# Weight groups two steps later, three weight splits inside the first expert stage, and spare matmuls in the sorted steps of the first attention

## The chip, the cores and the metric

The kernel runs on one core of a Trainium2 chip. The metric is the device time of one execution in microseconds (us), and the median over several executions is compared. Besides the DMA queues five engines work side by side, each through its own list in order: TensorE (PE), VectorE (DVE), ScalarE (ACT), GpSimd (POOL) and SyncE (SP). They wait for each other through semaphores.

## The reference

Four blocks follow one another on eight sequences of 512 tokens with 128 features. Each is added to its input and works on a layer norm of it. Shapes and scales are left out here.

```python
x = x + attn_a(layernorm(x), w_q, w_k, w_v1, w_v2)   # one head, causal
x = x + ffn(layernorm(x), Wg, W1, W2, W3)            # 8 experts, the top 2 per token
x = x + attn_b(layernorm(x), Q, K, V, W)             # 16 heads, causal
x = x + ffn(layernorm(x), Wg, W1, W2, W3)            # the same expert weights again

def ffn(x):
    s, idx = top_k(x @ Wg.T, 2)
    h = silu(x @ W1[e].T) * (x @ W2[e].T)
    return sum over the two chosen experts e of s_e * (h @ W3[e].T)
```

## The kernel before

Float products are made of halves: a value is split into a high half (ScalarE, a copy) and a low half (VectorE, the difference), and TensorE multiplies high by high, high by low and low by high. TensorE writes into PSUM banks. In the first attention three of them form a ring, a_ring: each use of the ring is a key, and a key may be written when the key three places earlier has been read out (ring_free).

The first attention, attention_a, runs in steps s from -1 to 10. Step s computes the attention scores of sequence s, the product with the values of sequence s-1, the output of sequence s-2, and the routing of sequence s-3 to its experts. Steps 3 to 10 are thus the sorted steps, with routing in them. Every engine has its own body(s), written out by hand, and that order is the order of its list.

Routing one sequence is a chain over all engines. VectorE takes moments, GpSimd takes a power (a_r_m_rstd, L375), VectorE makes the shift (L381), ScalarE normalises (a_r_rows, L388), TensorE transposes (L564), ScalarE copies (a_r_xn_t), TensorE makes the expert scores (L579), VectorE takes them over (L588), ranks them and places each token (the last line of it is L657, a_r_slot). GpSimd then issues eight indirect DMAs (L669) that scatter the rows to x_sorted. GpSimd's list for step s is: the power for sequence s-2, six scatters of sequence s-3, the norm of sequence s+3, a small copy (L555), two more scatters.

The expert weights are transposed meanwhile in 18 groups, three in each of steps 3 to 8: group(s, j) gives the number. A group is four transposes on TensorE (L891), a copy on ScalarE and a difference on VectorE (L329, L335 with the names w). The raw W3 takes the place of the raw W1 and is loaded by SyncE when group 5 has been transposed; after it on the same queue come the raw Q, K, V and W of the second attention (L831 to L836). The raw W is permuted on VectorE in step 9 (L1132), and transposed in step 10 (L898). The raw Q, K and V are split without a transpose: ScalarE makes the high half (L982) and VectorE the low half (L1074), 1024 columns each, at the end of step 9 and in step 10.

The expert stage, experts, has NT = 71 tiles of 128 rows. In its loop step s TensorE transposes tile s into the one turn_bank (L1216), makes gate and up of tile s-1 (L81 to L83), the down product of tile s-4 (L1250, L1252), and transposes the hidden rows of tile s-2 (L1238). ScalarE copies the turned tile (L1275), applies silu (L1280) and copies the turned hidden rows (L1285); VectorE sets the destinations (L1299), makes the low half of the tile (L1303), the hidden rows (L1309), the sum (L1315) and the low half of the hidden rows (L1321). TensorE may turn tile s only when the low half of tile s-1 has been made, since there is one turn_bank.

Of the kernel before, what the change touches and what calls it, by code (L numbers as in the profile page):

```python
# [4 lines left out]
F32 = mybir.dt.float32  # L5
F32R = mybir.dt.float32r
BF16 = mybir.dt.bfloat16
ALU = mybir.AluOpType
# [3 lines left out]
P = 128  # L12
# [37 lines left out]
def live(b):  # L50

    return not isinstance(b, int) or 0 <= b < NB
# [676 lines left out]
def attention_a(nc, g, pl, ins):  # L729
# [3 lines left out]
    NG, PER = 18, 3  # L733
# [3 lines left out]
    def group(s, j):  # L737

        return PER * (s - 3) + j if s >= 3 and 0 <= PER * (s - 3) + j < NG else None
# [14 lines left out]
    with ExitStack() as ctx:  # L754
# [35 lines left out]
        b_in = [sem(f"b_in{i}") for i in range(4)]  # L790
        b_hi_done = sem("b_hi_done")
        b_lo_done = sem("b_lo_done")
# [21 lines left out]
        def direct(i):  # L814

            hi, lo = (part[:].rearrange("p (h q) -> p h q", h=NH) for part in (g.b_q, g.b_k, g.b_v)[i])
            return qkv_raw[i].rearrange("p q h -> p h q"), (1.0 / 128, 1.0, 1.0)[i], hi, lo

# [4 lines left out]
        def _(sp):  # L823
# [10 lines left out]
            for i, w in enumerate((Q, K, V)):  # L834
                sp.dma_start(qkv_raw[i], w.rearrange("q d h -> d q h")).then_inc(b_in[i], 16)
            sp.dma_start(qkv_raw[3], W).then_inc(b_in[3], 16)  # L836
# [30 lines left out]
        def _(pe):  # L867
# [63 lines left out]

            def body(s):
# [18 lines left out]
                if live(s - 3):  # L951
                    route_score(nc, pe, g, rt, rg, s - 3)
# [9 lines left out]
                if live(s):  # L962
                    pe.wait_ge(sc.exp_done, s * QT + QT)
# [10 lines left out]
        def _(act):  # L974
# [3 lines left out]

            def direct_hi(i):
                raw, scale, hi, lo = direct(i)  # L980
                act.wait_ge(b_in[i], 16)
                nc.scalar.activation(hi, raw, ACT.Copy, scale=scale).then_inc(b_hi_done, 1)  # L982

            def body(s):
# [39 lines left out]
                if s == NB + 1:  # L1024
                    direct_hi(0)
                    direct_hi(1)
                if s == NB + 2:
                    direct_hi(2)
# [6 lines left out]
        def _(dve):  # L1035
# [35 lines left out]
            def direct_lo(i):  # L1071
                raw, scale, hi, lo = direct(i)
                dve.wait_ge(b_hi_done, i + 1)
                nc.vector.scalar_tensor_tensor(lo, raw, scale, hi.bitcast(F32), ALU.mult,  # L1074
                                               ALU.subtract).then_inc(b_lo_done, 1)

            def body(s):
# [10 lines left out]
                if s == NB + 2:  # L1088
                    direct_lo(1)
# [33 lines left out]
                if s == NB + 2:  # L1123
                    direct_lo(2)
# [705 lines left out]
```

## Time and profile before

| what | us |
|---|---|
| median of three runs | 1431.07 (1427.03 to 1431.91) |
| the profiled execution, its own time | 1429.52 |
| its span, first to last instruction | 1427.7 |
| first attention, to the end of the last scatter | 0 to 171.8 |
| first expert stage, first to last transposed tile | 180.2 to 332.9 |

The span is the part of the time that the trace shows; some 2 us lie outside it. Stretches are given in us from the start of the span. The change touches the first 345 us; what comes later has the same instructions in the same order. Of the whole span TensorE is busy 83%, VectorE 77%, ScalarE 67% and GpSimd 53%.

### The profile page before, as it was taken

The numbers are of one execution on the slowest core, as the hardware profiler recorded it, in microseconds if no ns is written. First come the engines' busy times: TensorE is split into PE (matmuls) and PEld (weight loads), VectorE is DVE, ScalarE is ACT, GpSimd is POOL, SyncE is SP. The second block draws the span as 40 slices with busy tenths as digits, with TensorE's granted clock in tenths as the row PEclk, the third lists the DMA queues.
The fourth block names the chain that finished last, engine by engine and source line by source line (L and its number), as shares of the span: only waits on it lengthen the run. The fifth ranks groups of instructions, "written<-read, shape, count | busy, mean of one in ns | idle before, by whom it ended". The sixth has DMA issues, their size and how long they took to land. (4 is left out here: it accounts for less than half of the span.)

```text
span 1427.7 us, 28006 instructions
## 1 busy us (share of the span) xinstructions
PE 1186.7 (83%) x7865; PEld 1018.1 (71%) x7865; DVE 1096.9 (77%) x2819; ACT 949.7 (67%) x2522; POOL 763.1 (53%) x949
## 2 busy tenths in 40 slices
PE   4887299995599989889989989899899895399991
PEld 3776189994477777777777777777777774299991
DVE  4998467774388888888888888888888885377873
ACT  3666244442388888888888888888888885144440
POOL 2266624443255655665765855765765656244443
PEclk9988589998699999999999999999999998599996
DMA  9991122221465555655565555655566551122216
GB/s 281 350 126 53 38 61 60 62 61 30 103 136 129 123 131 133 141 133 122 131 155 128 127 131 133 145 130 124 131 138 137 131 125 38 33 62 62 61 50 183
DMA packets 122658, 165.15 MB, mean 116 GB/s; under 512 B 40164, under 2 KB 84079, under 8 KB 122512
## 3 DMA queue, kind: packets, MB, share of 16 engines
q1 hardware_dynamic: 109648, 144.34, 42.8%
q0 software_dynamic: 8640, 16.93, 3.9%
q10 hardware_dynamic: 4224, 2.10, 0.5%
q8 instruction: 71, 1.16, 0.3%
q14 instruction: 75, 0.61, 0.1%
HBM read 26.59 MB, written 36.96 MB: 45 GB/s over the span
## 5 line engine op out<-in xcount | busy, mean ns | idle before, releaser
L1504 POOL TENSOR_TENSOR b_probs<-b_probs,b_recip 128x128 f32<-128x128 f32 (+3 forms) x512 | 352.7, 719 | 299.5 <-DVE b_recip L1737 299.5
L335 DVE TENSOR_TENSOR b_pt_lo<-b_ring,b_pt_hi 128x512 fp32r<-128x512 f32 (+1 forms) x384 | 229.6, 598 | 105.9 <-ACT b_pt_hi L329 103.7
L460 ACT ACTIVATE b_probs<-b_s_bank,b_neg_max 128x256 f32<-128x256 f32 (+3 forms) x512 | 266.9, 532 | 48.2 <-DVE b_neg_max L452 48.2
L1342 POOL DMA_INDIRECT y_rows<-f_y_sb,f_dest x142 | 139.2, 980 | 191.8 <-DVE f_y_sb L1315 186.5
L452 DVE TENSOR_REDUCE b_neg_max<-b_s_bank 128x1 f32<-128x256 f32 (+3 forms) x512 | 218.9, 477 | 11.5 <-PE b_s_bank L444 11.5
L1552 PE MATMUL b_s_bank<-b_stack 128*128 128x256 f32 (+3 forms) x1024 | 209.4, 340 | 13.1 <-DMA b_stack<-b_qk 7.3
L329 ACT ACTIVATE b_pt_hi<-b_ring 128x512 fp32r<-128x512 f32 (+1 forms) x384 | 205.1, 535 | 13.5 <-PE b_ring L400 10.4
L400 PE MATMUL b_ring<-ident,b_probs 128*128 128x128 f32 x1280 | 190.6, 281 | 16.6 <-DVE b_qk L335 15.3
L469 PE MATMUL b_pv_bank<-b_pt_hi,b_v 128*128 128x512 f32 (+3 forms) x512 | 160.6, 325 | 47.9 <-DVE b_pt_lo L335 47.8
L1285 ACT ACTIVATE f_hid_hi<-f_hid_bank 128x384 fp32r<-128x384 f32 x142 | 69.9, 492 | 158.0 <-PE f_hid_bank L1238 158.0
L400 PEld LDWEIGHTS b_ring<-ident,b_probs 128*128 128x128 f32 x1280 | 140.6, 141 | 45.1 <-DVE b_qk L335 24.5
L1552 PEld LDWEIGHTS b_s_bank<-b_stack 128*128 128x128 f32 x1024 | 140.2, 192 | 23.9 <-ACT b_probs L460 10.0
L469 PE MATMUL b_pv_bank<-b_pt_lo,b_v 128*128 128x512 f32 (+3 forms) x512 | 145.6, 322 | 0.0
L469 PEld LDWEIGHTS b_pv_bank<-b_pt_hi,b_v 128*128 128x128 f32 x512 | 96.2, 188 | 66.7 <-DVE b_pt_lo L335 58.7
L1321 DVE TENSOR_TENSOR f_hid_lo<-f_hid_bank,f_hid_hi 128x384 fp32r<-128x384 f32 x142 | 79.2, 558 | 59.5 <-ACT f_hid_hi L1285 59.3
L1250 PE MATMUL f_y_bank<-w,f_hid_hi 128*128 x426 | 115.8, 340 | 4.0 <-DVE f_y_sb L1315 2.9
L460 ACT ACTIVATION_READ_ACCUMULATOR b_probs<-b_s_bank,b_neg_max 128x1 f32 x512 | 107.6, 210 | 0.0
L469 PEld LDWEIGHTS b_pv_bank<-b_pt_lo,b_v 128*128 128x128 f32 x512 | 96.3, 188 | 7.7
L329 ACT ACTIVATE b_qk<-b_ring 128x512 fp32r<-128x512 f32 x128 | 73.0, 594 | 37.1 <-DMA b_stack<-b_qk 23.6
L1250 PEld LDWEIGHTS f_y_bank<-w,f_hid_hi 128*128 128x128 f32 x426 | 79.9, 188 | 24.6 <-issue 19.4
L1252 PE MATMUL f_y_bank<-w,f_hid_lo 128*128 x426 | 94.9, 223 | 0.0
L1743 DVE TENSOR_TENSOR b_y<-b_pv_bank,b_y 64x512 f32<-64x512 f32 x128 | 87.4, 683 | 4.2 <-ACT b_y L1664 2.2
(305 smaller groups left out, 2957.7 us busy)
## 6 DMA issues: line engine op xcount, KB each, us to landing
b_stack<-b_qk SPq DMA_DIRECT2D x128, 384.0 KB, 5.0
b_stack<-b_qk SPq DMA_DIRECT2D x128, 256.0 KB, 4.9
x_sorted<-a_blank SPq DMA_DIRECT2D x64, 260.0 KB, 4.7
b_stack<-b_qk SPq DMA_DIRECT2D x128, 128.0 KB, 5.0
f_xs<-x_sorted SPq DMA_DIRECT2D x142, 65.0 KB, 1.8
b_yc<-y_rows SPq DMA_DIRECT2D x16, 256.0 KB, 4.2
f_yc<-y_rows SPq DMA_DIRECT2D x16, 256.0 KB, 5.1
y_rows<-f_y_sb,f_dest POOLq DMA_INDIRECT x142
```

Of the source, the lines that this page charges most:

```text
L329: nc.scalar.activation(dst, src(rg.of(key)), ACT.Copy).then_inc(rg.hi_done, 1)
L335: nc.vector.tensor_tensor(dst, src(rg.of(key)), hi.bitcast(F32), ALU.subtract).then_inc(rg.lo_done, 1)
L400: last = nc.tensor.transpose(rg.of(keys[k])[:, to:to + P], probs[:, P_AT[i] + j * P:P_AT[i] + j * P + P], ident[:])
L452: nc.vector.tensor_reduce(sc.neg_max[:, i:i + 1], s_tile(sc, i), AX.X, ALU.max, negate=True).then_inc(sc.max_done, 1)
L460: nc.scalar.activation(probs[:, P_AT[i]:P_AT[i] + (i + 1) * P], s_tile(sc, i), ACT.Exp, bias=sc.neg_max[:, i:i + 1], accum_out=sums[:, i:i ...
L469: last = nc.tensor.matmul(pv_bank[:, j * P:T], v_at(j), pt[part][:, PT_AT[j]:PT_AT[j] + T - j * P], start=(j == 0 and part == 0), stop=(j ...
L1250: nc.tensor.matmul(y_bank[:, 0:2 * P], hi[:, c * P:c * P + P], w3[:, bass.ds(at, 2 * P)], start=c == 0, stop=False)
L1252: last = nc.tensor.matmul(y_bank[:, 0:P], lo[:, c * P:c * P + P], w3[:, bass.ds(at, P)], start=False, stop=c == HC - 1)
L1342: nc.gpsimd.indirect_dma_start(out=g.y_rows, out_offset=bass.IndirectOffsetOnAxis(dest[:, i:i + 1], 0), in_=y_sb[i % NY][:], in_offset=Non ...
L1504: nc.gpsimd.tensor_tensor(part, part, recip[:, i:i + 1].to_broadcast([P, (i + 1) * P]), ALU.mult).then_inc(probs_done, 1)
L1552: nc.tensor.matmul(s_tile(sc, i), stack[u % 2][:, 0, i * P:i * P + P], stack[u % 2][:, part, 0:(i + 1) * P], start=(i == S_GROUPS[group][0 ...
L1743: nc.vector.tensor_tensor(y[row:row + KD, :], pv_bank[0:KD, :], y[row:row + KD, :], ALU.add).then_inc(y_done, 1)
```

## The change

Four things are changed.

- Weight groups start in step 5 instead of step 3 (SINCE): they run in steps 5 to 10. The load of W3, which waits for group 5, and the loads of Q, K, V and W behind it move with them.
- The three splits of Q, K and V leave steps 9 and 10 and go into the first expert stage, at the end of its loop steps 20, 35 and 50: ScalarE makes the high half, VectorE waits for it and makes the low half.
- TensorE gets spare(key): four plain matmuls of the identity with itself into a ring bank that is written over right after. It is called ahead of the expert scores in steps 3 to 10, and ahead of the transposes of the probabilities in steps 3 to 7: eight such matmuls in steps 3 to 7, four in steps 8 to 10.
- The semaphores of the loads of Q, K, V and W live until the expert stage ends, which is therefore built inside the same scope.

```diff
-    NG, PER = 18, 3
+    NG, PER, SINCE = 18, 3, 5
...
-        return PER * (s - 3) + j if s >= 3 and 0 <= PER * (s - 3) + j < NG else None
+        return PER * (s - SINCE) + j if s >= SINCE and PER * (s - SINCE) + j < NG else None
...
+            def spare(key):
+                ring_free(pe, rg, key)
+                for _ in range(4):
+                    nc.tensor.matmul(rg.of(key)[:, 0:P], g.ident[:], g.ident[:], start=True, stop=True)
...
                 if live(s - 3):
+                    spare(("scores", s - 3))
                     route_score(nc, pe, g, rt, rg, s - 3)
...
                 if live(s):
+                    if s >= 3:
+                        spare(turns(s)[0])
                     pe.wait_ge(sc.exp_done, s * QT + QT)
...
-                if s == NB + 1:
-                    direct_hi(0)
-                    direct_hi(1)
-                if s == NB + 2:
-                    direct_hi(2)
...
-                if s == NB + 2:
-                    direct_lo(1)
...
-                if s == NB + 2:
-                    direct_lo(2)
...
-                    direct_lo(0)
...
+    SPLIT_AT = {20: 0, 35: 1, 50: 2}
...
+                if out is None and s in SPLIT_AT:
+                    raw, scale, hi, lo = direct(SPLIT_AT[s])
+                    act.wait_ge(g.b_in[SPLIT_AT[s]], 16)
+                    nc.scalar.activation(hi, raw, ACT.Copy, scale=scale).then_inc(b_hi_done, 1)
...
+                if out is None and s in SPLIT_AT:
+                    raw, scale, hi, lo = direct(SPLIT_AT[s])
+                    dve.wait_ge(b_hi_done, SPLIT_AT[s] + 1)
+                    nc.vector.scalar_tensor_tensor(lo, raw, scale, hi.bitcast(F32), ALU.mult,
+                                                   ALU.subtract).then_inc(b_lo_done, 1)
```

TensorE's list at the end of step 3, before and then now (a_r_taken are the chosen experts, f_raw the raw weights, a_probs the probabilities):

```order
L624 MATMUL a_ring<-a_r_taken,ones_bf 128x16
L624 MATMUL a_ring<-a_r_taken,ones_bf 128x8
L891 MATMUL a_ring<-ident,f_raw 128x128 x8
L400 MATMUL a_ring<-ident,a_probs 128x128 x10
L874 MATMUL a_s_bank<-a_k_twice_hi,a_q_stack 128x256
```

```order
L624 MATMUL a_ring<-a_r_taken,ones_bf 128x16
L624 MATMUL a_ring<-a_r_taken,ones_bf 128x8
L927 MATMUL a_ring<-ident 128x128 x4
L400 MATMUL a_ring<-ident,a_probs 128x128 x10
L866 MATMUL a_s_bank<-a_k_twice_hi,a_q_stack 128x256
```

The eight weight transposes have left this step, and a spare group (L927) stands ahead of the transposes of the probabilities.

TensorE's list in the middle of step 3, around the expert scores (L579), now:

```order
L469 MATMUL a_pv_bank<-a_pt_hi,a_v 128x128
L469 MATMUL a_pv_bank<-a_pt_lo,a_v 128x128
L927 MATMUL a_ring<-ident 128x128 x4
L579 MATMUL a_ring<-wg,a_r_xn_t 128x8 x4
L81 MATMUL a_ring<-xn_hi,a_wq_hi 128x512
```

A second spare group stands between the product with the values and the expert scores, which followed each other directly before.

VectorE's list from the placing of sequence 6 (step 9) to the scores of sequence 7 (step 10), before and then now (wb are the weights of the second attention, w here is W3):

```order
L657 TENSOR_REDUCE a_r_slot<-a_r_of_place 128x8
L1132 TENSOR_SCALAR a_probs<-w_raw 128x1024
L1074 SCALAR_TENSOR_TENSOR wb_q_lo<-q_raw,wb_q_hi 128x1024
L335 TENSOR_TENSOR wb_w_lo<-a_ring,wb_w_hi 128x512 x2
L381 SCALAR_TENSOR_TENSOR a_r_m_shift<-a_r_m_mv,a_r_m_rstd 128x4
L1074 SCALAR_TENSOR_TENSOR wb_k_lo<-k_raw,wb_k_hi 128x1024
L588 COPY a_r_scores<-a_ring 128x32
```

```order
L657 TENSOR_REDUCE a_r_slot<-a_r_of_place 128x8
L335 TENSOR_TENSOR w<-a_ring,w 128x4x128 x2
L1112 TENSOR_SCALAR a_probs<-w_raw 128x1024
L335 TENSOR_TENSOR wb_w_lo<-a_ring,wb_w_hi 128x512 x2
L381 SCALAR_TENSOR_TENSOR a_r_m_shift<-a_r_m_mv,a_r_m_rstd 128x4
L335 TENSOR_TENSOR w<-a_ring,w 128x4x128
L588 COPY a_r_scores<-a_ring 128x32
```

Two W3 groups stand ahead of the permuted W now, and a third where the split of K stood.

VectorE's list at the end of loop step 20 of the first expert stage, now:

```order
L1308 TENSOR_REDUCE f_y_sb<-f_y_bank 128x128
L1314 TENSOR_TENSOR f_hid_lo<-f_hid_bank,f_hid_hi 128x384
L1319 SCALAR_TENSOR_TENSOR wb_q_lo<-q_raw,wb_q_hi 128x1024
L1292 COPY_PREDICATED f_dest<-f_p_valid,f_xs 128x1
L1296 TENSOR_TENSOR f_xs_lo<-f_turn_bank,f_xs_hi 128x128
```

The split of Q stands between two tiles, ahead of the low half of the next tile (f_xs_lo); before, f_dest followed f_hid_lo directly.

## Rows read from the trace of the kernel before

**Rows 1.** Stretches: length; PE, PEld, DVE, ACT, POOL busy; granted clock; DMA share; GB/s.

```profile
80.00:90.00 10.00, 9.70 (x66) 8.76 (x65) 9.52 (x33) 7.04 (x18) 7.60 (x8) 0.83 0.92 211
...
150.00:160.00 10.00, 3.29 (x17) 2.71 (x17) 6.05 (x16) 4.37 (x7) 8.31 (x8) 0.50 0.12 40
...
190.00:200.00 10.00, 9.93 (x75) 9.40 (x75) 7.58 (x23) 4.90 (x15) 3.96 (x4) 1.00 0.23 61
```

**Rows 2.** Order of time, step 4: start us, duration us, engine, line, out<-in.

```profile
72.35 0.68 DVE L335 TENSOR_TENSOR w_lo<-a_ring,w_hi 128x512 fp32r<-128x512 f32 x1
...
73.31 1.01 PE L579 MATMUL a_ring<-wg,a_r_xn_t 128*128 128x8 f32 x8
...
74.93 0.18 DVE L588 COPY a_r_scores<-a_ring 128x32 f32<-128x32 f32 x1
```

**Rows 3.** Order of time, a plain f32 matmul at the end of the first attention.

```profile
163.41 1.65 PE L716 MATMUL a_ring<-a_r_spread,ones 128*128 128x384 f32 x2 [6.01 <-DVE a_r_spread L706]
```

**Rows 4.** Order of time, GpSimd from step 7 on (in brackets the idle time before).

```profile
125.06 1.03 POOL L669 DMA_INDIRECT x_sorted<-a_r_rows,a_r_slot  x1 [0.98 <-DVE a_r_slot L657]
...
136.45 1.03 POOL L669 DMA_INDIRECT x_sorted<-a_r_rows,a_r_slot  x1 [0.20 <-issue]
...
147.10 1.85 POOL L375 TENSOR_TENSOR a_r_m_rstd<-a_r_m_veps,minus_half 128x4 f32<-128x4 f32 x1
...
150.49 1.79 POOL L669 DMA_INDIRECT x_sorted<-a_r_rows,a_r_slot  x1 [0.30 <-issue]
...
157.35 1.62 POOL L555 COPY a_r_rows<-dest 128x8 int32<-128x8 int32 x1
...
161.69 0.96 POOL L669 DMA_INDIRECT x_sorted<-a_r_rows,a_r_slot  x1 [0.30 <-issue]
...
170.82 0.95 POOL L669 DMA_INDIRECT x_sorted<-a_r_rows,a_r_slot  x1 [0.30 <-issue]
```

**Rows 5.** Order of time, the routing chain in steps 8 to 10.

```profile
131.55 0.19 DVE L588 COPY a_r_scores<-a_ring 128x32 f32<-128x32 f32 x1 [0.21 <-PE a_ring L579]
...
140.17 1.87 PE L579 MATMUL a_ring<-wg,a_r_xn_t 128*128 128x8 f32 x8 [0.75 <-ACT a_r_xn_t L329]
...
145.10 0.21 DVE L657 TENSOR_REDUCE a_r_slot<-a_r_of_place 128x8 int32<-128x64 f32 x1
145.22 1.01 DVE L1132 TENSOR_SCALAR a_probs<-w_raw 128x1024 f32<-128x1024 f32 x1
...
148.93 0.69 DVE L335 TENSOR_TENSOR wb_w_lo<-a_ring,wb_w_hi 128x512 fp32r<-128x512 f32 x1 [0.16 <-ACT wb_w_hi L329]
...
157.08 1.88 DVE L1074 SCALAR_TENSOR_TENSOR wb_v_lo<-v_raw,wb_v_hi 128x1024 fp32r<-128x1024 f32 x1
...
159.56 0.21 DVE L657 TENSOR_REDUCE a_r_slot<-a_r_of_place 128x8 int32<-128x64 f32 x1
```

**Rows 6.** Order of time: a split's high half, and one step of the expert stage.

```profile
153.71 1.92 ACT L982 ACTIVATE wb_v_hi<-v_raw 128x1024 fp32r<-128x1024 f32 x1
...
237.94 0.28 DVE L1303 TENSOR_TENSOR f_xs_lo<-f_turn_bank,f_xs_hi 128x128 fp32r<-128x128 f32 x1
...
238.72 0.27 PE L1216 MATMUL f_turn_bank<-ident,f_xs 128*128 128x128 f32 x1
...
238.92 0.49 ACT L1285 ACTIVATE f_hid_hi<-f_hid_bank 128x384 fp32r<-128x384 f32 x1 [1.04 <-PE f_hid_bank L1238]
```

**Rows 7.** Line L1216 in the first expert stage: durations in ns, first and last start.

```profile
L1216 PE MATMUL f_turn_bank<-ident,f_xs x71: 272/273/475, 180.2 to 332.6; 128*128 128x128 f32 x71
```

**Rows 8.** Stretches of 2 us in step 5 and at the expert stage's start.

```profile
92.00:94.00 2.00, 0.74 (x7) 0.63 (x6) 1.87 (x7) 1.93 (x5) 1.68 (x3) 1.00 0.76 70
94.00:96.00 2.00, 1.05 (x9) 0.93 (x9) 1.97 (x5) 0.00 (x0) 1.62 (x2) 0.54 0.90 96
...
184.00:186.00 2.00, 2.00 (x9) 1.93 (x9) 1.20 (x4) 0.69 (x3) 0.00 (x0) 0.50 0.24 62
186.00:188.00 2.00, 1.88 (x13) 1.65 (x11) 1.42 (x5) 1.31 (x4) 0.00 (x0) 0.92 0.27 67
```

More of the change, by code:

```diff
@@ L789, in attention_a @@
         n_xn_done = sem("n_xn_done")
-        b_in = [sem(f"b_in{i}") for i in range(4)]
-        b_hi_done = sem("b_hi_done")
-        b_lo_done = sem("b_lo_done")
         perm_done = sem("perm_done")
@@ L812, in perm_group @@
                     [by_tile(part[:, i * 4 * P:(i + 1) * 4 * P]) for part in g.b_w])
-        def direct(i):
-            hi, lo = (part[:].rearrange("p (h q) -> p h q", h=NH) for part in (g.b_q, g.b_k, g.b_v)[i])
-            return qkv_raw[i].rearrange("p q h -> p h q"), (1.0 / 128, 1.0, 1.0)[i], hi, lo
         in_tiles = lambda count: lambda bank: bank[:, 0:count * P].rearrange("p (k w) -> p k w", w=P)
@@ L834, in _ @@
             for i, w in enumerate((Q, K, V)):
-                sp.dma_start(qkv_raw[i], w.rearrange("q d h -> d q h")).then_inc(b_in[i], 16)
-            sp.dma_start(qkv_raw[3], W).then_inc(b_in[3], 16)
+                sp.dma_start(qkv_raw[i], w.rearrange("q d h -> d q h")).then_inc(g.b_in[i], 16)
+            sp.dma_start(qkv_raw[3], W).then_inc(g.b_in[3], 16)
             for i in range(2):
@@ L977, in weights_hi @@
                 split_hi(nc, act, rg, ("w", i), parts[0], in_tiles(len(tiles)))
[L979 to L982, printed above, removed]
             def body(s):
@@ L1069, in weights_lo @@
                     nc.vector.memset(w3_raw.rearrange("p (e h) -> p e h", e=NE)[:, :, EH:HW], 0.0).then_inc(padded, 1)
[L1071 to L1075, printed above, removed]
             def body(s):
@@ L1130, in body @@
                 if s == NB + 1:
-                    dve.wait_ge(b_in[3], 16)
+                    dve.wait_ge(g.b_in[3], 16)
                     nc.vector.tensor_scalar(w_perm.rearrange("p (h v) -> p h v", h=NH),
@@ L1186, in experts, with direct @@
             stored = sem("stored")
+        if out is None:
+            b_hi_done = sem("b_hi_done")
+            b_lo_done = sem("b_lo_done")
+        def direct(i):
+            hi, lo = (part[:].rearrange("p (h q) -> p h q", h=NH) for part in (g.b_q, g.b_k, g.b_v)[i])
+            return g.qkv_raw[i][:].rearrange("p q h -> p h q"), (1.0 / 128, 1.0, 1.0)[i], hi, lo
         block = ctx.enter_context(nc.Block())
@@ L1800, in build @@
                 g.f_in = [loaded(f"f_in{i}") for i in range(4)]
+                g.b_in = [loaded(f"b_in{i}") for i in range(4)]
                 prepare(nc, g, ins)
                 attention_a(nc, g, pl, ins)
-            experts(nc, g, "f1", pl)
+                experts(nc, g, "f1", pl)
         with ExitStack() as half:
```

## The prediction, made before the changed kernel was run

> **What bounds the kernel now.** I read the stretches of the span first, then the order of time in the first attention and in one step of the first expert stage; the rest of the span has the same instructions in both kernels and is taken as unchanged. In the sorted steps of the first attention VectorE is the bound: 9.52 us busy of 10, TensorE 9.70 with its clock at 0.83 [rows 1]. At the end of the attention it is GpSimd with its scatters, 8.31 of 10, while TensorE is busy for 3.29 at the low level of its clock, 0.50 [rows 1]. In the expert stage it is TensorE, 9.93 of 10, with VectorE at 7.58 beside it [rows 1].
>
> From 125.06 on GpSimd has no idle time before any scatter beyond 0.2 to 0.3 of issue; the first scatter of sequence 4 at 125.06 still waited 0.98 for the placing on VectorE, that of sequence 5 at 136.45 and of sequence 7 at 161.69 did not, and the last starts at 170.82 [rows 4]. So the attention ends as early as GpSimd can work off its list from there, unless a placing comes late.
>
> **Steps 3 and 4 without weight groups.** Each step loses three differences of some 0.68 on VectorE [rows 2], 4.1 us in both. The spare group takes part of it back. A plain f32 matmul of 384 columns took 1.65 in two records at the low clock [rows 3], so 0.55 per 128 columns there and half at the high level: four cost some 1.8 low and 0.9 high. They stand right ahead of the expert scores. In step 4 the scores run 73.31 to 74.32 and VectorE takes them at 74.93 [rows 2]: 0.61 of slack. Without the group at 72.35 VectorE arrives 0.68 earlier, at 74.25, and with the spares the scores end 0.9 later, at 75.2: a stall of 1.0. The other two groups stand behind the placing, so each step gains some 1.4 behind it and loses 0.3 ahead of it. In steps 5 and 6, which keep their groups, the spares cost 0.9 - 0.6 = 0.3 each, step 7 some 0.9. The spares ahead of the transposes fall beside VectorE's work on the groups; where there are no groups they start earlier than the transposes did before, so I take 0 for them in steps 3 to 6 and up to 0.7 in step 7.
>
> Walked through the steps, the placing of sequences 0 to 4 moves by some +0.3, -0.8, -1.4, -1.5 and -0.6, and that of sequence 5 by +0.9: in step 8 VectorE already waits 0.21 for the scores at 131.55 [rows 5], so there the 0.9 counts in full. GpSimd's work for sequence 5 starts at 136.7 against 136.45. What the lighter steps gain is used up by then.
>
> **Steps 9 and 10.** Two things meet. GpSimd is freed of the splits: beside the low halves the power at 147.10 took 1.85, a scatter 1.79 and the small copy 1.62 [rows 4], against about 1.05, 0.96 and 0.2 for the others of their kind: 3.0 us too much. With those gone, and all placings in time, the last scatter would be 2.4 earlier. But the placings come later. In step 9 the high half of a W3 group (0.6) stands ahead of the copy of the turned rows and the spares ahead of the scores; at the low clock the spares take 1.8, of which 0.7 falls into TensorE's wait before the scores at 140.17 [rows 5]. The placing of sequence 6 moves from 145.31 to 146.9. Behind it the differences of two W3 groups, limited by their transposes at the low clock, push the permuting (145.22 before) to about 149.3, its differences (148.93 before) to 153.0, and with them the shift of sequence 7; the spares add 1.1 again, and the split of V that delayed the last placing (157.08) no longer does, 1.3 back [rows 5]. The placing of sequence 7 moves from 159.77 to some 163.5. GpSimd would be free for it at 159.5, so it now waits; its first scatter goes from 161.69 to 164.3, and the end is 2.6 later. If the clock is high through both steps, the placing comes at 156.5 and the end is 2.4 earlier. TensorE gets more work here, so I take +2.0, near the low end, since the rows show 0.50 [rows 1]; the range is -2.4 to +4.5, the top for scatters that land later, because the late loads of Q to W now fall beside those of sequences 3 to 5. The memory of Q to W itself is in time: the loads shift by some 29 us, to about 139, and W is wanted at 149.
>
> **The splits in the expert stage.** ScalarE takes 1.92 for a high half, VectorE 1.88 for the low half behind it [rows 5, 6]. In the step shown, ScalarE copies the hidden rows at 238.92 [rows 6]; the split's high half would run from 239.3 to 241.2, the low half from 241.3 to 243.2, and the destination and the low half of the next tile (some 0.3 in sequence, the low half alone 0.28 [rows 6]) would end at 243.5. TensorE turns a tile every (332.6 - 180.2) / 70 = 2.18 us [rows 7], so behind 238.72 its next turn is due at 240.9 and is held until that low half is there: 2.6 us. Nothing else is in TensorE's list in between that may run, and with 0.07 idle of 10 it can't catch up. Three splits: +7.8. The bounds are 1.3 each, were VectorE to get through while TensorE still has the rest of the step to do, and 3.3, VectorE's whole delay: 3.9 to 9.9. I take 7.8, since the chain is read from one undisturbed step.
>
> A pause can also cost the clock. In step 5 TensorE is busy 0.74 of two microseconds, and the granted clock falls from 1.00 to 0.54 in the two that follow [rows 8]; at the stage's start it is still 0.50 at 184 to 186, with TensorE busy throughout, and 0.92 after [rows 8]. Some 3.4 us at the low level lose 1.7. I count one such fall in three pauses, +1.7, bounds 0 and 6. [...]
>
> **The sum.** Attention +2.0, splits +7.8, clock +1.7: +11.5. The profiled execution took 1429.5, so 1441.0; the median of the three runs is 1431.07, 1.5 above it, and gives 1442.5. A measurement of this kernel can tell about 0.3%, 4.3 us, from no change, so slower begins at 1435.4 and faster ends at 1426.8.
>
> **The rivals.** First, the spares hold the clock. Then TensorE's transposes and scores in steps 5 to 10 run at the high level, all placings are in time, and the attention ends 2.4 earlier: -2.4 + 7.8 = +5.4, 1436.5, or 1438 with one fall of the clock. For it: the low stretches of steps 3 to 7 follow pauses and runs of transposes, and the spares are plain matmuls put there. Against it: at 150 to 160 TensorE has 3.29 us of work in 10, and the spares add 2 in a step of 13. [...]
>
> Second, all three pauses drop the clock for longer than a step: +2 + 7.8 + 3 x 1.9 = +15.5, 1446.5. For it stands step 5, against it that TensorE is dense on both sides of each pause here.
>
> Third, on the other side: the placing of each sequence stays ahead of GpSimd, so that the 4.1 us taken from VectorE in steps 3 and 4 reach GpSimd's start of sequence 4 (125.06, waiting 0.98 for VectorE), and the splits vanish behind TensorE. Then the scatters begin 4.1 earlier, GpSimd saves its 3.0, and the end is some 7 earlier: 1424 to 1426. It decides at two points: whether the expert scores of step 4 end before VectorE asks for them, and whether TensorE turns the tile behind step 20's split without a pause. Against it are the 0.61 of slack [rows 2] and the one turn_bank. If only the first holds, -7 + 7.8 is no change.
>
> Fourth, the change doesn't do what it says: the spares never raise the clock at all and only take time. That is what the forecast assumes for steps 9 and 10; if steps 5 to 7 also gain nothing it costs 1 us more, inside its range.
>
> **How the numbers follow.** The forecast has 0.56, with its own range 1438 to 1447; the first rival 0.18, the second 0.12, the third 0.05, its half case of no change 0.09. Slower by over 0.3%: 0.56 + 0.12 + 0.14 of the first rival's 0.18 = 0.82; within: 0.04 + 0.09 = 0.13; faster 0.05. The range leaves out the third rival, the half case and the top of the second: 1434 to 1448.
>
> **What would show it.** In the changed kernel's profile: VectorE waiting about 1 us for the expert scores (L579 to the copy behind it) in steps 3 and 4; GpSimd idle by 3 to 5 us before the first scatter of sequence 7, with the last scatter starting at 171 to 175; three pauses of TensorE of 2.3 to 2.9 us before a turned tile in the expert stage, and that stage longer by 7 to 10; the rest of the span, from 345 on, as long as before. The prediction is wrong if GpSimd runs through to the last scatter without a wait, if those three pauses are under 1.5 us each, or if a later stage changes its length.

## The result, and the profile after

The changed kernel takes 1440.37 us (median of ten runs, 1436.52 to 1444.26) against 1431.49 for the kernel before in the same series: a ratio of 1.0066, 95% interval 1.0051 to 1.0081, that is 8.9 us more. Its profiled execution took 1444.86 us with a span of 1443.1, which is 4.5 above its own median; the execution of before that is shown lies 2.0 below its median. So 6.5 of the 15.3 us between the two traces belong to these two executions and not to the change, and the experiments below are needed to tell which.

Lines after have moved: the turned tile is L1205 (before L1216), the low half of the tile L1296, the splits L1278 (ScalarE) and L1319 (VectorE), the spares L927. The chain of routing keeps its numbers.

The stretches of the kernel after, the first three for [rows 1] and the last four around the first split (columns as there):

```profile
80.00:90.00 10.00, 10.00 (x69) 9.11 (x68) 8.73 (x33) 5.93 (x16) 6.41 (x7) 0.86 0.13 43
150.00:160.00 10.00, 7.15 (x32) 6.66 (x32) 2.54 (x5) 4.44 (x9) 8.01 (x10) 0.50 0.14 47
190.00:200.00 10.00, 9.81 (x73) 9.07 (x72) 8.00 (x24) 4.91 (x15) 2.97 (x3) 1.00 0.22 58
230.00:232.00 2.00, 0.21 (x2) 0.00 (x0) 1.53 (x1) 1.34 (x4) 0.00 (x0) 1.00 0.11 33
232.00:234.00 2.00, 1.18 (x4) 1.10 (x5) 2.00 (x8) 0.28 (x1) 0.00 (x0) 0.73 0.00 0
234.00:236.00 2.00, 2.00 (x9) 2.00 (x9) 0.86 (x3) 0.46 (x1) 0.98 (x1) 0.50 0.22 66
236.00:238.00 2.00, 2.00 (x16) 2.00 (x16) 1.12 (x4) 1.05 (x3) 0.43 (x1) 0.92 0.13 33
```

In the sorted steps TensorE has become as full as VectorE was (10.00 of 10 at 80 to 90, VectorE 8.73). At 150 to 160 it has twice the work it had, and the clock is at 0.50 all the same. In the expert stage an undisturbed stretch is as before, but at 230 TensorE stops, and for some 3 us behind the stop the clock is at its low level.

The order of time on VectorE and GpSimd after, for [rows 2, 4]: VectorE takes the expert scores in steps 3 and 4, then the first scatters of sequences 0, 5 and 7 and the last scatter.

```profile
57.95 0.19 DVE L588 COPY a_r_scores<-a_ring 128x32 f32<-128x32 f32 x1 [0.81 <-PE a_ring L579]
...
73.53 0.19 DVE L588 COPY a_r_scores<-a_ring 128x32 f32<-128x32 f32 x1 [0.71 <-PE a_ring L579]
...
65.35 1.19 POOL L669 DMA_INDIRECT x_sorted<-a_r_rows,a_r_slot  x1 [3.20 <-DMA x_sorted<-a_blank]
...
138.95 1.03 POOL L669 DMA_INDIRECT x_sorted<-a_r_rows,a_r_slot  x1 [2.58 <-DVE a_r_slot L657]
...
163.90 0.96 POOL L669 DMA_INDIRECT x_sorted<-a_r_rows,a_r_slot  x1 [3.66 <-DVE a_r_slot L657]
...
172.74 0.95 POOL L669 DMA_INDIRECT x_sorted<-a_r_rows,a_r_slot  x1 [0.30 <-issue]
```

GpSimd, which ran through from 125 on before, now waits for the placing of sequences 5 and 7, and its last scatter starts 1.9 us later. The first scatter of all waits for the blanking of x_sorted, in both kernels, and its start moves between 63.4 and 66.4 from one profiled execution to another. The attention is therefore compared below by its length from the first scatter to the last: 104.4 before, 107.4 in this execution.

The order of time at the first split of the kernel after, and the line of the turned tile in the first expert stage for [rows 7]:

```profile
228.47 1.97 ACT L1278 ACTIVATE wb_q_hi<-q_raw 128x1024 fp32r<-128x1024 f32 x1
...
230.47 1.88 DVE L1319 SCALAR_TENSOR_TENSOR wb_q_lo<-q_raw,wb_q_hi 128x1024 fp32r<-128x1024 f32 x1 [1.30 <-ACT wb_q_hi L1278]
232.27 0.21 DVE L1292 COPY_PREDICATED_SCALAR f_dest<-f_p_valid,f_xs 128x1 int32 x1
232.39 0.28 DVE L1296 TENSOR_TENSOR f_xs_lo<-f_turn_bank,f_xs_hi 128x128 fp32r<-128x128 f32 x1
...
232.82 0.37 PE L1205 MATMUL f_turn_bank<-ident,f_xs 128*128 128x128 f32 x1 [2.60 <-DVE f_xs_lo L1296]
```

```profile
L1205 PE MATMUL f_turn_bank<-ident,f_xs x71: 272/273/477, 183.2 to 347.7; 128*128 128x128 f32 x71
```

VectorE waits 1.30 for the high half, works 1.88, and TensorE stands for 2.60 ahead of the turned tile; at the other two splits it stands for 2.41 and 2.54. From the first to the last turned tile the stage takes 164.5 us against 152.4: 12.1 more. All waits of TensorE for that low half in the stage, from the list of waits (us in total, times, the longest); the fourth is one of 0.19 at 190:

```profile
PE f_turn_bank L1205 <- DVE f_xs_lo L1296: 7.7, 4, 2.6
```

The pauses are 7.7 of the 12.1. The rest, 4.4, is the work behind the pauses at the low clock: the tile behind each takes 3.50 to 3.75 us from start to start instead of about 2.17. From the last turned tile to the end it is 1095.4 us, against 1095.1 before.

### The profile page after: what moved, and what is told of

The parts are those of the page before. It is cut to its first block and busy times, and to the rows that moved or that the text cites. A ratio compares the mean times of both kernels' runs of the same rounds, so it can differ in the third digit from the quotient of the medians.

```text
span 1443.1 us, 28212 instructions
## 1 busy us (share of the span) xinstructions
PE 1210.8 (84%) x7969; PEld 1043.4 (72%) x7969; DVE 1099.1 (76%) x2819; ACT 949.3 (66%) x2522; POOL 758.8 (53%) x949
## 5 line engine op out<-in xcount | busy, mean ns | idle before, releaser
L400 PE MATMUL b_ring<-ident,b_probs 128*128 128x128 f32 x1280 | 191.2, 281 | 12.7 <-DVE b_qk L335 12.1
L460 ACT ACTIVATION_READ_ACCUMULATOR b_probs<-b_s_bank,b_neg_max 128x1 f32 x512 | 107.4, 210 | 0.0
```

Source lines behind the costliest of these rows:

```text
L400: last = nc.tensor.transpose(rg.of(keys[k])[:, to:to + P], probs[:, P_AT[i] + j * P:P_AT[i] + j * P + P], ident[:])
L460: nc.scalar.activation(probs[:, P_AT[i]:P_AT[i] + (i + 1) * P], s_tile(sc, i), ACT.Exp, bias=sc.neg_max[:, i:i + 1], accum_out=sums[:, i:i ...
```

## The experiments

Two theories stand against each other at first: that the splits in the expert stage make the loss, or that the late groups and the spares do.

**The splits alone**: the changed kernel with groups from step 3 again and without spares.

```diff
-    NG, PER, SINCE = 18, 3, 5
+    NG, PER, SINCE = 18, 3, 3
-                    spare(("scores", s - 3))
...
-                        spare(turns(s)[0])
```

> The kernel before with one part of the change: the three splits of Q, K and V go from steps 9 and 10 to loop steps 20, 35 and 50 of the expert stage. Groups start in step 3 and there are no spares. Theory (the splits make the loss): GpSimd is freed of the low halves beside it, its last scatter starts 2.4 us earlier (168.4), but TensorE pauses three times by 2.6 us before a turned tile and pays up to 1.5 us of clock after each: the expert stage is 9 to 12 us longer, in all 1438 to 1441. Rival (the splits are hidden, late groups and spares make the loss): the stage's length as before, 1429 to 1431.

Measured: 1439.89 us, 1.0064 [1.0042, 1.0085]. The stage and its waits:

```profile
L1197 PE MATMUL f_turn_bank<-ident,f_xs x71: 272/273/477, 174.6 to 339.3; 128*128 128x128 f32 x71
```

```profile
PE f_turn_bank L1197 <- DVE f_xs_lo L1288: 8.1, 3, 2.7
```

The stage is 164.6 long, 12.2 more than before, where 9 to 12 were expected. The last scatter starts at 165.18 (168.4 expected), but the first one starts earlier too; the attention's length is 101.8, some 2.6 less than before. This part alone makes the whole loss that is measured; the theory holds, with a stage a little longer than expected.

**The change without spares**, against the changed kernel.

```diff
-                    spare(("scores", s - 3))
...
-                    if s >= 3:
-                        spare(turns(s)[0])
```

> The changed kernel without the spare matmuls; groups from step 5 and the splits in the expert stage stay. Theory (spares only take time on TensorE, the clock falls with or without them): VectorE's waits for the expert scores shrink from 7.3 us in eight steps to some 3, the last scatter starts 1 to 2 us earlier than 172.7, the time is 1438 to 1440 against 1440.4. Rival (spares hold the clock up): without them the granted clock of 70 to 140 us is lower by 0.05 or more, the last scatter later than 174, the time 1442 to 1445.

Measured: 1440.88 us, 1.0072 [1.0050, 1.0095]: no difference to the changed kernel. VectorE's waits for the scores do shrink, from 7.3 in eight to 3.5 in three, and the attention is 101.6 long instead of 107.4, far more than the 1 to 2 expected. Nothing of it arrives in the median. The clock does depend on the spares, by a little; the changed kernel, and in the second fence this run (columns as above):

```profile
70.00:140.00 70.00, 61.75 (x448) 57.42 (x448) 59.12 (x213) 40.84 (x101) 45.92 (x52) 0.88 0.52 88
```

```profile
70.00:140.00 70.00, 55.71 (x384) 49.35 (x382) 61.27 (x227) 42.78 (x105) 50.94 (x58) 0.84 0.57 93
```

That is 0.04, just under the 0.05 at which the rival began, and its later scatter and longer time did not come. So the trace and the time disagree on the spares; the next run does the same from the other side.

**The spares alone**, in the kernel before.

```diff
+                    spare(("scores", s - 3))
                     route_score(nc, pe, g, rt, rg, s - 3)
...
+                    if s >= 3:
+                        spare(turns(s)[0])
```

> The kernel before with the spare matmuls added, nothing else. Theory (they only take time, 0.3 to 1.0 us of VectorE's in each sorted step, part of it behind GpSimd's list): 1432 to 1435 against 1431.5, the last scatter 0 to 3 us later than 170.8. Rival (they hold the clock): the granted clock of 130 to 170 us rises from 0.5 to 0.76 to nearly 1, the placing of the last sequences comes earlier, and as GpSimd is the bound there the time stays or falls by up to 1: 1430.5 to 1431.5.

Measured: 1430.78 us, 0.9989 [0.9975, 1.0004]: no change. That is the rival's time and not the theory's (1432 to 1435), and the granted clock of 130 to 170 us does rise, from 0.56 to 0.73, though not to nearly 1. But the rival's reason fails, as the placings do not come earlier: the attention is 109.0 long against 104.4, the last scatter starts at 174.39. VectorE's two largest waits of the attention, from the list of waits of this run:

```profile
DVE a_r_scores L588 <- PE a_ring L579: 6.9, 7, 4.0
DVE a_pt_lo L335 <- ACT a_pt_hi L329: 4.3, 5, 1.3
```

Before, the second of these was 0.8 in two: the spares ahead of the transposes make the turned probabilities late, and VectorE waits for them. In the trace 3.2 of the loss of 4.5 are given back behind the expert stage, where the span is 1091.9 long instead of 1095.1, and 1.1 in that stage.

**The splits in pieces**, in the changed kernel: 24 pieces of 128 columns, in every second loop step.

```diff
-    SPLIT_AT = {20: 0, 35: 1, 50: 2}
+    PIECES = 8
+    SPLIT_AT = {18 + 2 * k: k for k in range(3 * PIECES)}
...
-                if out is None and s in SPLIT_AT:
-                    raw, scale, hi, lo = direct(SPLIT_AT[s])
+                if out is None and s - 1 in SPLIT_AT:
+                    raw, scale, hi, lo = piece(SPLIT_AT[s - 1])
```

> The changed kernel with each of the three splits cut in eight pieces of 128 columns, one piece in every second loop step from 18 to 64 of the expert stage, its low half one loop step after its high half. Theory (a pause arises because one block of 1.9 us, with a wait of 1.3 us for ScalarE ahead of it, doesn't fit into VectorE's 0.5 us of slack before the next turned tile): pieces of 0.3 us fit, no pause over 0.3 us, the clock stays at 1.00, the stage is as long as before, and the time falls by 9 to 12: 1428 to 1431. Rival (VectorE is so full in the expert stage that the work costs the same in pieces): 1437 to 1441.

Measured: 1433.26 us, 1.0019 [1.0004, 1.0033]. No pause of the splits is left and the clock stays at 1.00, but the stage is 157.3 long, 4.9 above before: with each piece a tile takes about 2.50 us from start to start, then 2.06 again. Between theory and rival. VectorE at one piece of this run, and the stage:

```profile
237.37 0.56 DVE L1320 TENSOR_TENSOR f_hid_lo<-f_hid_bank,f_hid_hi 128x384 fp32r<-128x384 f32 x1 [0.45 <-ACT f_hid_hi L1280]
237.85 0.36 DVE L1325 SCALAR_TENSOR_TENSOR wb_q_lo<-q_raw,wb_q_hi 128x128 fp32r<-128x128 f32 x1
238.13 0.20 DVE L1298 COPY_PREDICATED_SCALAR f_dest<-f_p_valid,f_xs 128x1 int32 x1
238.25 0.28 DVE L1302 TENSOR_TENSOR f_xs_lo<-f_turn_bank,f_xs_hi 128x128 fp32r<-128x128 f32 x1
```

```profile
L1211 PE MATMUL f_turn_bank<-ident,f_xs x71: 272/273/474, 180.0 to 337.3; 128*128 128x128 f32 x71
```

The low half stands behind the low half of the hidden rows, where VectorE has work to do, and right behind a place where it waits 0.45 for ScalarE anyway. The high half (0.42 on ScalarE) stands ahead of the copy of the turned tile, which then comes 0.3 later. The next run moves both.

**The pieces in the engines' idle places.** The high half moves ahead of ScalarE's copy of the turned hidden rows, the low half between VectorE's sum and the low half of the hidden rows; splits alone, no late groups and no spares.

```diff
+                if out is None and s in SPLIT_AT:
+                    raw, scale, hi, lo = piece(SPLIT_AT[s])
+                    dve.wait_ge(b_hi_done, SPLIT_AT[s] + 1)
+                    nc.vector.scalar_tensor_tensor(lo, raw, scale, hi.bitcast(F32), ALU.mult,
+                                                   ALU.subtract).then_inc(b_lo_done, 1)
                 i = s - 2
                 if 0 <= i < NT:
                     dve.wait_ge(hid_hi_done, i + 1)
```

> The kernel before, with the splits moved to the expert stage in eight pieces of 128 columns each, and each piece put where its engine waits anyway: the high half ahead of the copy of the turned hidden rows (ScalarE waits there 1.0 to 1.2 us for TensorE), the low half in the same loop step between the sum and the low half of the hidden rows (VectorE waits there 0.45 us for ScalarE). Groups from step 3, no spares. Theory (what the pieces cost in the run of pieces before, 2.50 us for a tile with a piece against 2.06 to 2.2, came from their place in the list): tiles every 2.17 us throughout, stage 152 to 153 us, attention 3 to 5 shorter than before's by the freed GpSimd, 1426 to 1428. Rival (VectorE's total work sets the price): stage 156 or more, 1431 to 1433.

Measured: 1428.33 us, 0.9983 [0.9970, 0.9995], faster than before by 2.4 us, and 0.3 above the range expected; the attention is 102.0 long against 104.4, where 3 to 5 less were expected. VectorE at one piece, and the stage:

```profile
216.50 0.42 DVE L1306 TENSOR_REDUCE f_y_sb<-f_y_bank 128x128 f32<-128x256 f32 x1 [0.18 <-PE f_y_bank L1239]
216.84 0.37 DVE L1311 SCALAR_TENSOR_TENSOR wb_q_lo<-q_raw,wb_q_hi 128x128 fp32r<-128x128 f32 x1
217.37 0.56 DVE L1317 TENSOR_TENSOR f_hid_lo<-f_hid_bank,f_hid_hi 128x384 fp32r<-128x384 f32 x1 [0.16 <-ACT f_hid_hi L1276]
```

```profile
L1203 PE MATMUL f_turn_bank<-ident,f_xs x71: 272/273/473, 176.2 to 327.9; 128*128 128x128 f32 x71
```

The wait for ScalarE has shrunk from 0.45 to 0.16, the piece is paid out of it, and the stage takes 151.7: the same 24 pieces cost 4.9 in one place and nothing in the other. Both halves of a piece were moved at once, so which of the two moves brought more is not shown.

**The changed kernel with these pieces** (late groups and spares as in the change), against the run before it.

```diff
-    NG, PER, SINCE = 18, 3, 3
+    NG, PER, SINCE = 18, 3, 5
...
+                    spare(("scores", s - 3))
...
+                        spare(turns(s)[0])
```

> The changed kernel (groups from step 5, spares) with the splits in the same 24 pieces and places as the run before it in this list. It differs from that one by the late groups and the spares alone. Theory (late groups and spares together change nothing that the median shows): the same time within 1.5 us, 1426 to 1429. Rival (they make the attention 2 us longer, as predicted): 1429 to 1431.

Measured: 1427.81 us, 0.9981 [0.9968, 0.9993]. The stage:

```profile
L1211 PE MATMUL f_turn_bank<-ident,f_xs x71: 272/273/477, 183.4 to 334.9; 128*128 128x128 f32 x71
```

Against the changed kernel, 12.6 less, or 11.8 when each of the two is taken against the kernel before in its own series (-2.9 and +8.9); the stage is 151.5 instead of 164.5. So the form and place of the splits are worth about 12 of the time and 13.0 of the trace, and the place of the pieces alone, against the run of pieces before (157.3), nearly 6 of the stage. Against the run before it, no difference in the time (0.5), although the attention of its trace is 107.3 long against 102.0.

**The pauses filled with matmuls.**

```diff
                 pe.wait_ge(xs_in[i % NX], i // NX * 16 + 16)
+                if out is None and i - 2 in SPLIT_AT:
+                    wait(pe, silu_done, i - 2)
+                    for _ in range(8):
+                        nc.tensor.matmul(gate_bank[(i - 1) % 2][:, 0:P], g.ident[:], g.ident[:], start=True, stop=True)
                 wait(pe, xs_lo_done, i)
```

> The changed kernel, with eight plain matmuls of the identity (1.11 us for four at the high level of the clock) on TensorE ahead of each of the three turned tiles that wait behind a split, into the gate bank that is written over next. Nothing else is changed. Theory (behind each pause of 2.6 us the clock falls to 0.50 for 3 us, which costs 1.3 to 1.6 each): the granted clock stays at 1.00 there, the two tiles at each split take 4.94 and 2.2 to 2.6 us instead of 4.94 and 3.5 to 3.8, the stage is 3 to 4.5 us shorter than 164.5, and the time 1436 to 1438. Rival (the low stretch has another cause, or the late tiles behind a pause run slowly by waits of their own): stage and time as before, 1440, or later by the matmuls.

Measured: 1441.09 us, 1.0070 [1.0054, 1.0087]. TensorE around the first split of this run, and the stretches:

```profile
226.45 1.95 PE L1207 MATMUL f_gate_bank<-ident 128*128 128x128 f32 x16
229.16 0.33 PE L1209 MATMUL f_turn_bank<-ident,f_xs 128*128 128x128 f32 x1 [0.76 <-DVE f_xs_lo L1300]
```

```profile
226.00:228.00 2.00, 2.00 (x20) 2.00 (x20) 1.13 (x1) 1.75 (x4) 0.32 (x1) 1.00 0.11 33
228.00:230.00 2.00, 1.24 (x9) 0.99 (x8) 2.00 (x6) 0.28 (x1) 0.00 (x0) 1.00 0.00 0
230.00:232.00 2.00, 2.00 (x16) 1.73 (x15) 1.70 (x5) 0.61 (x2) 0.98 (x1) 1.00 0.12 33
```

The tile waits as long as before (4.90 us from start to start), but the clock stays at 1.00, and the next tile takes 2.49 to 2.60 instead of 3.50 to 3.75. The stage is 160.6 instead of 164.5. That part of the theory holds; the time did not follow. In this trace the span behind the stage is 1099.8 long, 4.4 more than in the changed kernel's. The run with the same edit on the splits alone, below, settles the price.

**The low half one loop step later**, both halves whole (VectorE's part of the changed kernel, written for whole blocks).

```diff
-                if out is None and s in SPLIT_AT:
-                    raw, scale, hi, lo = direct(SPLIT_AT[s])
-                    dve.wait_ge(b_hi_done, SPLIT_AT[s] + 1)
+                if out is None and s - 1 in SPLIT_AT:
+                    raw, scale, hi, lo = direct(SPLIT_AT[s - 1])
+                    dve.wait_ge(b_hi_done, SPLIT_AT[s - 1] + 1)
```

> The changed kernel with the low half of each split one loop step behind its high half; both stay whole (1024 columns). Theory (of the pause of 2.6 us, 1.3 are VectorE's wait for ScalarE, and these vanish; the rest is 1.88 us of work less some 0.5 of slack): three pauses of 1.3 to 1.4 us, and if a shorter pause also spares the clock, 1440.4 - 3.9 - 4.3 = 1432; if the clock falls all the same, 1436.5. Rival (ScalarE's high half of 1.9 us alone holds TensorE up as long): 1439 to 1441.

Measured: 1435.99 us, 1.0035 [1.0023, 1.0046]. TensorE now pauses twice at each split:

```profile
229.50 0.30 PE L1211 MATMUL f_turn_bank<-ident,f_xs 128*128 128x128 f32 x1 [0.92 <-DVE f_xs_lo L1302]
...
233.16 0.30 PE L1211 MATMUL f_turn_bank<-ident,f_xs 128*128 128x128 f32 x1 [0.96 <-DVE f_xs_lo L1302]
```

```profile
230.00:232.00 2.00, 1.99 (x15) 1.67 (x14) 2.00 (x4) 0.58 (x2) 0.84 (x1) 1.00 0.14 33
232.00:234.00 2.00, 1.04 (x7) 0.76 (x6) 2.00 (x6) 0.77 (x2) 1.51 (x1) 1.00 0.00 0
234.00:236.00 2.00, 1.99 (x16) 1.70 (x16) 1.62 (x5) 0.55 (x2) 0.98 (x1) 1.00 0.24 66
```

The first pause is the rival's: the high half of 1.99 holds ScalarE's copy of the turned tile, and VectorE waits 1.37 for it. The second is the theory's, for VectorE's low half. So the wait that was taken away came back on ScalarE. TensorE's waits for the low half are 5.3 us in all instead of 7.7, and the clock does not fall behind them; the stage is 160.2 long, 4.3 less than in the changed kernel, and the time 4.4 less (3.6 against the kernel before in each one's series). The time is that expected for a fall of the clock (1436.5), but the clock did not fall: the agreement is luck.

**The pieces in place, with one other part of the change each**: groups from step 5 without spares, and spares with groups from step 3.

```diff
-    NG, PER, SINCE = 18, 3, 3
+    NG, PER, SINCE = 18, 3, 5
```

```diff
+                    spare(("scores", s - 3))
...
+                        spare(turns(s)[0])
```

> The splits in 24 pieces in their idle places as in the two runs before with that, groups from step 5, no spares. Theory (the late groups alone change nothing): 1427 to 1429.5, last scatter at 166 to 168, as without the late groups (166.8). Rival (late groups cost, and the spares gave it back in the run with both): 1430 to 1432, last scatter after 170.

> The splits in 24 pieces in their idle places, groups from step 3, spares in. Theory (the spares alone make the attention of the trace 3 to 6 us longer, but the median of the whole does not show it): last scatter at 169 to 173 against 166.8 without spares, the time 1427 to 1429.5. Rival (spares cost what the trace shows): 1431 to 1434. Second rival (they hold the clock and pay): below 1426.

Measured: 1429.23 us, 0.9981 [0.9968, 0.9995], with the late groups, and 1427.94, 0.9976 [0.9963, 0.9989], with the spares. With the two runs above (1428.33 with neither, 1427.81 with both) all four lie within 1.4 us: neither late groups nor spares change the time by more than these runs can tell. The attention's length is 102.0 with neither, 103.1 with the late groups, 107.6 with the spares, 107.3 with both: in the trace the spares cost 4 to 6 us and the late groups at most about 1. The stretch from 140 to 170 us with the spares, and in the second fence without (columns as above):

```profile
140.00:170.00 30.00, 13.71 (x64) 11.61 (x63) 14.08 (x57) 6.62 (x14) 21.28 (x24) 0.50 0.14 45
```

```profile
140.00:170.00 30.00, 7.96 (x36) 5.65 (x36) 11.53 (x44) 3.96 (x8) 21.74 (x23) 0.50 0.14 47
```

The spares give TensorE more to do there, and the clock is at 0.50 in both of this pair. Over all runs it is 0.50 to 0.67 in this stretch in the seven with spares, the spares alone having most, and 0.50 to 0.56 in the seven without; at 70 to 140 it is 0.88 to 0.91 against 0.84 to 0.87.

**The filled pauses, with the splits alone**: the edit of the filled run, in the first kernel of this section.

```diff
+                if out is None and i - 2 in SPLIT_AT:
+                    wait(pe, silu_done, i - 2)
+                    for _ in range(8):
...
```

> The run with the splits alone (whole, groups from step 3, no spares; 1439.9), with eight plain matmuls ahead of each of the three turned tiles that wait behind a split. Theory (the fall of the clock behind each pause costs 1.3 to 1.5 us): the stage is 160.5 to 161 instead of 164.6 and the time 1435.5 to 1436.5. Rival (the clock's loss is made up for elsewhere in the run, as in the changed kernel with the same matmuls, whose stage was 3.9 shorter and whose time was not): 1439 to 1441 with the same stage of 160.5 to 161.

Measured: 1436.43 us, 1.0030 [1.0016, 1.0043], 3.5 less than the same kernel without the fill; the stage is 161.1 long instead of 164.6, 3.6 less:

```profile
L1201 PE MATMUL f_turn_bank<-ident,f_xs x71: 272/273/477, 175.0 to 336.1; 128*128 128x128 f32 x71
```

Here trace and time agree, and the fall of the clock costs 1.2 us for each pause.

**Wider pieces in the idle places**: 12 of 256 columns, in every fourth step.

```diff
-    PIECES = 8
-    SPLIT_AT = {18 + 2 * k: k for k in range(3 * PIECES)}
+    PIECES = 4
+    SPLIT_AT = {18 + 4 * k: k for k in range(3 * PIECES)}
```

> The splits in the idle places in 12 pieces of 256 columns, one in every fourth loop step; groups from step 3, no spares. Theory (the place holds what fits in VectorE's wait of 0.45 us; a low half of 256 columns takes some 0.6): 0.1 to 0.3 us more for the tile behind each, stage 152.5 to 155, the time 1428 to 1431. Rival (the place alone matters): stage 151.7 and 1428.3 as with 128 columns.

Measured: 1430.70 us, 0.9997 [0.9985, 1.0009]. The stage is 152.0 long, as with the narrow pieces (151.7), so the rival has the stage: a low half of 0.60 us is still hidden. The time is 2.4 above that of the narrow pieces (1.9 against the kernel before in each one's series), which no part of the stage explains, and the attention (103.4 long) only 1.4. Two kernels whose traces are equal to about 1 us in the part that was edited can thus differ by some 2 us, and a gain of 2.4, as that of the pieces in place, is not to be read more finely than that.

Splits left in steps 9 and 10 together with the late groups were not tried: the halves of Q take the memory of raw weights which the late groups still read.

## Why the prediction was right or wrong

The time, 1440.4 against 1442.5, is inside the range and slower, as forecast. Of its three terms the pauses held, the clock was put too small, and the attention's is found in the trace but not in the time. The stage came out 2.6 longer than forecast and the rest some 5 shorter, so that the total is as near as it is by luck.

**What bounds the kernel, and the splits in the expert stage: right.** The split of 1.9 us is not hidden behind TensorE although VectorE is busy for only 7.6 of 10. The pause was put at 2.6 and the three are 2.60, 2.41 and 2.54, 7.6 in all against 7.8. The chain of [rows 6] carried it: VectorE has only about half a microsecond before the next turned tile, and 1.30 of wait plus 1.88 of work stand in it.

**The clock behind a pause: the mechanism right, the size wrong.** The step that failed is "I count one such fall in three pauses, +1.7". All three pauses were followed by the low level. That cost 3.6 to 3.9 us by the two filled runs; the tiles behind the pauses are 4.4 late in all in this trace. The stage is so 12.1 longer, where 7 to 10 were named as the sign. This is the second rival, to which I gave 0.12, with 1.2 to 1.5 for each fall in the place of 1.9. The argument against it, that TensorE is dense on both sides, was wrong: with 0.21 of two microseconds at 230 and dense work before, the clock fell. The trace of the kernel before had this already. In step 5 TensorE is dense until the pause of [rows 8], which is 1.76 long, and the weight transposes start only at 95.23, when the clock has fallen:

```profile
90.00:92.00 2.00, 2.00 (x13) 1.74 (x14) 1.83 (x16) 1.11 (x3) 0.00 (x0) 1.00 1.55 136
```

```profile
94.50 0.19 PE L621 MATMUL a_ring<-a_r_taken,tri 128*128 128x40 bf16 x1 [1.76 <-DVE a_q_stack L1115]
```

Steps 3 and 4 have the same pause of 1.76, and the clock is at 0.50 at 64 to 66 and 0.52 at 82 to 84: three falls in three pauses. In the changed kernel these pauses are 1.17 to 1.19, and the clock falls there too (0.58 at 64 to 66, 0.50 at 80 to 82 and at 94 to 96). The run with the later low half, on the other side, has six pauses of 0.67 to 0.96 with the clock at 1.00 behind them. The Trainium skill, "TensorE: Matmul & The Clock Gate", section "HAM oscillation", tells of such falls behind longer waits between bursts of matmuls. Here they came behind pauses of 1.17 to 2.60, and the measurement decides.

**The attention, +2.0: there in the trace, not in the time.** By its length from first to last scatter the attention of the change takes 107.4, 106.8, 107.3, 104.3 and 106.4 in the five runs that contain it unchanged, 106.4 in the mean, against 104.4 in the one trace of before: +2.0. The five spread from 104.3 to 107.4, so that the agreement is no closer than that. Taken apart, the splits' leaving gives 102.0, 101.8, 102.0 and 103.4, 102.3 in the mean or -2.1, where -2.4 was expected for the freed GpSimd. The rest is +4.1, and comes from the spares. The waits for the scores in steps 3 and 4 (0.81 and 0.71, about 1 expected), the first scatter of sequence 7 (163.90, 164.3 expected) and GpSimd's wait ahead of it (3.66, 3 to 5 expected) are as walked through. Two steps of the way were not: "I take 0" for the spares ahead of the transposes, where VectorE waits 4.0 in five for the turned probabilities (0.8 in two before), and with that the start of sequence 5, expected at 136.7 and found at 138.95. The price of a spare group also has a slip: four times 0.55 is 2.2 at the low level and 1.1 at the high one, not 1.8 and 0.9. Measured they are 1.92 and 1.10. In the time none of the +2.0 is seen: the run with the pieces in place and both other parts has this attention (107.3) and is 2.9 faster than before.

**The rest of the span: as long as before in this trace, and of changing length in others.** In six of the seven traces with spares the span behind the last turned tile is 1091.3 to 1095.4, 1092.5 in the mean; in the seventh, the changed kernel with filled pauses, it is 1099.8. In the seven without it is 1094.8 to 1100.8, 1096.9 in the mean. That is 4.4 less with the spares, or 3.4 with the seventh taken in, about what they cost in the attention, and it would account for a median that shows nothing of them. Most of the spread lies in the second attention, between its first and last output product: 787.9 to 791.1 in the six and 795.2 in the seventh, 791.1 to 795.6 without spares. With one trace of each kernel, and a clear exception, it is not shown that the spares make this difference, and no cause is. The second attention from 450 to 1150 us, and one of TensorE's waits in it (450 to 1180), in the run with the pieces in place and both other parts:

```profile
450.00:1150.00 700.00, 640.69 (x4185) 534.32 (x4186) 600.96 (x1382) 603.32 (x1619) 444.90 (x570) 1.00 0.59 134
```

```profile
PE b_ring L400 <- DVE b_qk L335: 10.8, 23, 0.8
```

The same in the run with the pieces in place and neither of them:

```profile
450.00:1150.00 700.00, 637.32 (x4152) 531.08 (x4151) 598.13 (x1375) 599.97 (x1607) 443.41 (x567) 1.00 0.58 132
```

```profile
PE b_ring L400 <- DVE b_qk L335: 13.5, 25, 1.1
```

The clock is at 1.00 in both, so it isn't that; in the same 700 us of this pair the run with the spares gets 33 matmuls further, and it waits less for the joined queries and keys (b_qk).

**The balance.** By the trace of the change itself: the start of the first scatter -1.0, attention +3.0, from there to the stage +1.1, stage +12.1, the rest +0.2: +15.4, of which 6.5 belong to the two executions. By the medians, each against the kernel before in its own series: the splits out of the attention and hidden -2.4, late groups and spares -0.5, the splits as whole blocks where they were put +11.8. These are differences along a row of kernels and add up to +8.9 by construction; what they show is that the loss is all in the last of them.

**The other rivals.** That the spares hold the clock in steps 5 to 10 (0.18) did not happen: 0.50 at 150 to 160, and a longer attention with them than without. They do raise it a little, by the ranges given above for 70 to 140 and 140 to 170. The Trainium skill, same page, section "Part 4: PE-mode transpose", says that transposes don't count for the clock as other matmuls do; the rise by plain matmuls fits that, but no run here separates the two kinds. At the pauses of the expert stage eight plain matmuls did hold the clock, at 1.00; there they follow dense work directly. The third rival (faster, 0.05) needed both the scores of step 4 in time and no pause, and had neither; its half case of no change (0.09) needed the first. The kernels with the pieces in place are what that rival would have been with the second condition alone: 1427.8 to 1429.2, faster than both.

## What to carry to other kernels

An engine with a quarter of its time free can still have no place for a block of 2 us: look at the longest delay that the engine waiting for it can bear, here half a microsecond, and cut the work to pieces that fit into a wait the engine has in every step. The same 24 pieces cost 4.9 us behind their neighbours and nothing ahead of them. A pause of the bounding engine must be priced with the clock behind it, and a change in an early stage must be timed over the whole run, since a trace of that stage alone would have blamed the spares for 4 us that the time does not show.

## What the runs showed that was not expected

- All three pauses of the changed kernel, 2.41 to 2.60 us, were followed by the clock's low level, though TensorE was dense before, as were three of 1.76 in the first attention of the kernel before; six pauses of 0.67 to 0.96 in the run with the later low half were not. Eight plain matmuls (1.95 us) in the pause kept the clock at 1.00 and gave back 1.2 to 1.3 us for each.
- The second attention takes 788 to 796 us in profiled executions with the same instructions, with the clock at 1.00 in both of the pair shown. It is shorter in six of the seven traces with spare matmuls in the first attention, and among the longest in the seventh; the cause stays open.
- GpSimd's power, 1.85 us beside a split's low half on VectorE [rows 4], takes 1.05 in the run with the pieces in place (below, order of time on GpSimd), and the attention is 2.1 shorter without the splits.

```profile
145.67 1.05 POOL L375 TENSOR_TENSOR a_r_m_rstd<-a_r_m_veps,minus_half 128x4 f32<-128x4 f32 x1
```
